# Keys and values of a cross attention loaded by half sequences in a ring of four, from the self attention on

## The diff under test

Keys and values stay in the same two buffers, now allocated from the layer-0 MLP on, but are loaded in halves of 750 keys (6 tiles): four halves make a ring, each with a semaphore of its own. The first four halves are issued in the block of the self attention. In the cross attention the half n (4 to 15) is issued when the products of half n - 4 are done, and TensorE waits at every sixth tile for its half. The nine expert loads are issued one by one behind the halves 4 to 12, in another order (the router's weights fifth instead of first).

```diff
--- before.py
+++ after.py
@@ -1447,6 +1447,11 @@
         slopes = [(2.0 ** (-2.0 ** -(np.log2(H) - 3))) ** (i + 1) for i in range(H)]
         with nc.Block() as block:
 
+            @block.sync
+            def _(sp):
+                for n in range(4):
+                    load_half(sp, k, n)
+
             @block.gpsimd
             def _(pool):
 
@@ -1581,8 +1586,7 @@
         w, bqk, rows_of, rs, mask_i = k.c1_weights
         q_T = sb("c1_qT", [128, C2, TOKENS])
         q_heads = sb("c1_qheads", [128, C2, 8, TOKENS])
-        k_T = sb("c1_kT", [128, 2, C2, S])
-        v = sb("c1_v", [KP, 2, TILES, H, HD + 1])
+        k_T, v = k.c1_kv
         clipped = sb("c1_clipped", [KP, 2, H * T])
         probs = sb("c1_probs", [KP, 3, H * T])
         attend = sb("c1_attend", [KP, 2, KT])
@@ -1592,9 +1596,8 @@
         ctx_T = sb("c1_ctxT", [128, C2, TOKENS])
         delta = sb("c1_delta", [TP, TT, D])
         ps = ctx.enter_context(nc.psum_tensor("c1_ps", [128, 8, 512], F32))
-        s = k.sems("c1", "experts l0 l1 q q_sb q_heads zero attend scored "
+        s = k.sems("c1", "experts q q_sb q_heads zero attend scored "
                    "clip exp pv link acc_sb turned rows merged ctx_out y rs var2 std2 " + NORM_SEMS)
-        loaded = [s["l0"], s["l1"]]
         y = ps[0:TP, 0:2, :].rearrange("p b (t n) -> p (b t) n", n=D)
 
         def sequences(engine, tile, later=(), at_end=()):
@@ -1639,19 +1642,14 @@
 
             @block.sync
             def _(sp):
-                def load(b, parity):
-
-                    if not (isinstance(b, int) and b < 2):
-                        sp.wait_ge(s["pv"], b * TILES - TILES)
-                    sp.dma_start(k_T[:, parity], k.k1_T.rearrange("(c p) n -> p c n", p=128)[
-                        :, :, bass.ds(b * S, S)]).then_inc(loaded[parity], 16)
-                    sp.dma_start(v[:, parity].rearrange("p t h e -> p t (h e)"), k.v1.rearrange(
-                        "(t p) n -> p t n", p=KP)[:, bass.ds(b * TILES, TILES), :]).then_inc(loaded[parity], 16)
-                load(0, 0)
-                load(1, 1)
-                load_experts(sp, k, d, s["experts"])
-                for b in range(2, B):
-                    load(b, b % 2)
+                def load(n):
+                    sp.wait_ge(s["pv"], (n - 3) * HALF_TILES)
+                    load_half(sp, k, n)
+
+                for n in range(4, 2 * B):
+                    load(n)
+                    if n - 4 < EXPERT_LOADS:
+                        load_expert(sp, k, d, s["experts"], n - 4)
                 sp.wait_ge(s["experts"], 16 * EXPERT_LOADS)
 
             @block.tensor
@@ -1679,10 +1677,10 @@
 
                 def tile(b, parity, i):
                     n = b * TILES + i
-                    if i == 0:
-                        pe.wait_ge(loaded[parity], 32 + (b - parity) * 16)
-                        if isinstance(b, int) and b == 0:
-                            pe.wait_ge(s["q_heads"], C2)
+                    if i % HALF_TILES == 0:
+                        pe.wait_ge(k.half_loaded[2 * parity + i // HALF_TILES], 32 * (b // 2 + 1))
+                    if n == 0:
+                        pe.wait_ge(s["q_heads"], C2)
                     since(pe, s["clip"], n, 2)
                     for c in range(C2):
                         for a in range(2):
@@ -1849,6 +1847,7 @@
     k.c1_weights = (sb(cross, "c1_w", [128, 2, C2, D]), sb(cross, "c1_bqk", [128, 2, C2]),
                     {n: sb(cross, f"c1_{n}", [KP, D]) for n in ("bo", "gamma", "beta")},
                     sb(cross, "c1_rs", [TP, 1]), sb(cross, "c1_maski", [KP, KT], I32))
+    k.c1_kv = (sb(cross, "c1_kT", [128, 2, C2, S]), sb(cross, "c1_v", [KP, 2, S // KP, H, HD + 1]))
     k.a1_weights = (sb(own, "a1_w", [128, 3, C2, D]), sb(own, "a1_wo", [128, C2, D]),
                     sb(own, "a1_bqk", [128, 2, C2]), sb(own, "a1_bv", [TP, D]), sb(own, "a1_bo", [TP, D]))
 
@@ -1873,6 +1872,21 @@
     return 7 + 5 + len(rows_of)
 
 
+HALF = S // 2
+HALF_TILES = HALF // KP
+
+
+def load_half(sp, k, n):
+
+    k_T, v = k.c1_kv
+    parity, half = n // 2 % 2, n % 2
+    keys, tiles = slice(half * HALF, (half + 1) * HALF), slice(half * HALF_TILES, (half + 1) * HALF_TILES)
+    sp.dma_start(k_T[:, parity, :, keys], k.k1_T.rearrange("(c p) n -> p c n", p=128)[:, :, n * HALF:(n + 1) * HALF])\
+        .then_inc(k.half_loaded[n % 4], 16)
+    sp.dma_start(v[:, parity, tiles].rearrange("p t h e -> p t (h e)"), k.v1.rearrange("(t p) n -> p t n", p=KP)[
+        :, n * HALF_TILES:(n + 1) * HALF_TILES, :]).then_inc(k.half_loaded[n % 4], 16)
+
+
 def expert_weights(nc, ctx, k):
 
     sb = lambda n, sh: ctx.enter_context(nc.sbuf_tensor(n, sh, F32))
@@ -1880,14 +1894,19 @@
                  sb("f1_wd", [128, EC + SC, D]))
 
 
-def load_experts(sp, k, d, loaded):
+def load_expert(sp, k, d, loaded, i):
+
     wr, wgu, sgu, wd = k.experts
-    sp.dma_start(wr[:], d["f1_wr"].rearrange("(c p) n -> p c n", p=128)).then_inc(loaded, 16)
-    for i in range(2):
+    if i < 2:
         sp.dma_start(wgu[:, i], d["f1_Wgu"][i].rearrange("(c p) n -> p c n", p=128)).then_inc(loaded, 16)
-        sp.dma_start(sgu[:, i], d["f1_Sgu"][i].rearrange("(c p) n -> p c n", p=128)).then_inc(loaded, 16)
-    sp.dma_start(wd[:, 0:EC, :], d["f1_Wd"].rearrange("(c p) n -> p c n", p=128)).then_inc(loaded, 16)
-    for n in range(EC, EC + SC):
+    elif i < 4:
+        sp.dma_start(sgu[:, i - 2], d["f1_Sgu"][i - 2].rearrange("(c p) n -> p c n", p=128)).then_inc(loaded, 16)
+    elif i == 4:
+        sp.dma_start(wr[:], d["f1_wr"].rearrange("(c p) n -> p c n", p=128)).then_inc(loaded, 16)
+    elif i == 5:
+        sp.dma_start(wd[:, 0:EC, :], d["f1_Wd"].rearrange("(c p) n -> p c n", p=128)).then_inc(loaded, 16)
+    else:
+        n = EC + i - 6
         at = (n - EC) * 128
         sp.dma_start(wd[0:size(n), n, :], d["f1_Sd"][at:at + size(n), :]).then_inc(loaded, 16)
 
@@ -2067,6 +2086,8 @@
                 expert_weights(nc, ctx, k)
             if n in (2, 5):
                 k.renew_sems()
+            if n == 2:
+                k.half_loaded = [k.sem(f"c1_half{i}") for i in range(4)]
             sublayer(nc, k, d)
```

## The computation

```python
# x (8, 56, 256), ctx_2048 (8, 1500, 256), 16 heads of 16
x = _layernorm(x + _L1_attn_ref(x, ...))
# _L1_xattn_ref:
q = _nan_clean(proj(hs, Wq, bq, S))
k = _nan_clean(proj(at, Wk, bk, T))      # at = ctx_2048
v = _nan_clean(proj(at, Wv, bv, T))
scores = jnp.einsum('bhsd,bhtd->bhst', q, k) / scale
scores = jnp.clip(scores, -50.0, 50.0)
scores = jnp.where(attend, scores, -10000.0)
scores = jnp.clip(scores, -50.0, 50.0)
probs = jax.nn.softmax(scores, axis=-1)
...
ctx = jnp.einsum('bhst,bhtd->bhsd', probs, v)
delta = _layernorm-like(rs * (ctx @ Wo.T + bo)) * ln_gamma + ln_beta
x = _layernorm(x + delta)
x = _layernorm(x + _L1_ffn_ref(x, ...))  # 8 experts of 176, a shared one of 352
```

## The kernel as it stood

| | |
|---|---|
| median of 3 runs | 2118.14 us (2116.51 to 2120.32) |
| the profiled execution, its own time | 2118.8 us |
| its span | 2116.8 us |
| TensorE matmul (PE) busy | 1850.5 us, 87% |
| VectorE (DVE) busy | 1388.2 us, 66% |
| ScalarE (ACT) busy | 1100.3 us, 52% |
| TensorE waiting for c_v in the layer-1 cross attention | 41.2 us in 7 waits, the longest 17.8 us |
| scores of a tile, eight matmuls (L1690) | 349 ns each (median) |
| HBM read and written | 89.78 MB, 38.55 MB |

### One profiled run, no edit

One profiled execution on the slowest core, in us unless ns is written; L12 is line 12 of the kernel. 1 busy time (PEld: TensorE's weight loads), 2 busy tenths in 40 slices (PEclk: granted clock), 3 DMA queues, 4 the chain that ended last, 5 costly groups with the idle time before them and its releaser, 6 DMA issues. The chain is left out here.

```text
span 2116.8 us, 38630 instructions
## 1 busy us (share of the span) xinstructions
PE 1850.5 (87%) x15222; PEld 984.8 (47%) x15222; DVE 1388.2 (66%) x2437; ACT 1100.3 (52%) x1573; POOL 968.3 (46%) x1021
## 2 busy tenths in 40 slices
PE   7986999869989999999999999999996594888678
PEld 3575888634433333333333333333332393666444
DVE  1444777759988888888888888888211352565522
ACT  2251566544256666666666656666774252555411
POOL 1001455469556667666667767677784100000000
PEclk9997999869989999999999999999998656899889
DMA  5002444674411221211112111100110103543000
GB/s 206 1 1 60 116 121 117 141 119 125 124 37 32 45 48 27 43 42 33 42 27 48 38 32 40 43 24 16 41 41 11 58 1 97 200 145 130 19 1 9
DMA packets 103179, 132.20 MB, mean 62 GB/s; under 512 B 8879, under 2 KB 94707, under 8 KB 102644
## 3 DMA queue, kind: packets, MB, share of 16 engines
q1 hardware_dynamic: 102148, 128.39, 22.9%
q10 hardware_dynamic: 864, 1.51, 0.2%
HBM read 89.78 MB, written 38.55 MB: 61 GB/s over the span
## 5 line engine op out<-in xcount | busy, mean ns | idle before, releaser
L1094 DVE TENSOR_REDUCE c_top<-c_ps 128x1 f32<-128x500 f32 x1344 | 827.4, 670 | 122.5 <-PE c_ps L855 97.6
L777 POOL TENSOR_SCALAR c_values<-c_values 125x896 f16<-125x896 f32 x768 | 719.7, 937 | 334.0 <-ACT c_values L1283 301.1
L1283 ACT ACTIVATE c_values<-c_ps 125x896 f32<-125x896 f32 x768 | 660.7, 915 | 352.2 <-PE c_ps L923 351.8
L935 PE MATMUL c_ps<-c_values,c_total 125*32 125x448 f32 x3072 | 369.3, 552 | 1.5 <-POOL c_values L777 1.5
L855 PE MATMUL c_ps<-kx,c_qx 64*128 64x500 f16 x1152 | 305.5, 387 | 21.1 <-DVE c_top L1094 11.1
L923 PE MATMUL c_ps<-c_qx,kx 64*125 64x448 f16 x1536 | 269.8, 362 | 4.1 <-ACT c_values L1283 3.9
L855 PEld LDWEIGHTS c_ps<-kx,c_qx 64*128 64x128 f16 x1152 | 76.0, 93 | 267.0 <-DVE c_top L1094 176.6
L797 PE MATMUL c_ps<-shared_w,c_rows 128*125 128x256 f32 x768 | 186.4, 386 | 0.0
L1775 DVE TENSOR_SCALAR c_clipped<-c_ps 125x896 f32<-125x896 f32 x96 | 104.0, 1089 | 89.8 <-PE c_ps L1690 88.1
L797 PEld LDWEIGHTS c_ps<-shared_w,c_rows 128*125 128x125 f32 x768 | 147.6, 192 | 25.1 <-issue 0.4
L1926 POOL MEMSET f_select<- 8x1408 f32 x1 | 1.3, 1261 | 335.6 <-POOLq L66 335.6
(11 more groups left out here) (274 smaller groups left out, 2089.4 us busy)
## 6 DMA issues: line engine op xcount, KB each, us to landing
c_rows<-in_ctx_T SPq DMA_DIRECT2D x96, 250.0 KB, 5.3
kx<-k_parts SPq DMA_DIRECT2D x192, 93.8 KB, 3.8
v<-c_halves SPq DMA_DIRECT2D x48, 265.6 KB
c_v<-v SPq DMA_DIRECT2D x8, 1593.8 KB
k_parts<-c_parts SPq DMA_DIRECT2D x48, 250.0 KB, 2.6
k_T<-c_kback SPq DMA_DIRECT2D x48, 250.0 KB
c_kT<-k_T SPq DMA_DIRECT2D x8, 1500.0 KB
f_wgu<-in_f_Wgu SPq DMA_DIRECT2D x2, 1408.0 KB, 10.5
```

The costliest lines, as they stand in the source:

```text
L777: nc.gpsimd.tensor_scalar(probs[:, n % SLOTS], expo[:, n % SLOTS], ROUND_AT, 1.0, ALU.add, ALU.mult).then_inc(s["rounded"], 1)
L935: nc.tensor.matmul(ps[32 * g:32 * g + 32, 3, 0:TOKENS], total[:], expo[:, n % SLOTS, g % 2, :], start=(at == 0), stop=False, skip_group_ch ...
L1094: nc.vector.tensor_reduce(top[:, pair % 2, tile, at:at + 1], ring(n)[:, 0:BLOCK], AX.X, ALU.max)\
L1283: nc.scalar.activation(expo[:, n % SLOTS], ps[0:KP, 4 + 2 * (n % 2):6 + 2 * (n % 2), 0:TOKENS], ACT.Exp, scale=UNSCALE, bias=LN255).then_i ...
```

## Measured

New time over old: 0.9825, so faster.

| | before | after |
|---|---|---|
| median | 2119.23 us (2116.51 to 2122.23, 4 runs) | 2082.51 us (2080.4 to 2083.44, 4 runs) |
| ratio of the times | | 0.9825, 95% interval 0.9808 to 0.9842 |
| span of the profiled execution | 2116.8 us | 2081.5 us |
| the block's first matmul to the first tile | 22.8 us | 11.0 us |
| first tile of the first to first tile of the eighth sequence | 173.1 us | 148.0 us |

The kernel became 36.7 us faster. In the two traces the difference of the spans is 35.3 us: 11.8 us at the first tile, 25.1 us between the first and the eighth sequence, 0.3 us behind it, less 1.9 us by which the block happened to begin later (1772.22 against 1770.33 us; 1.6 of it was already there at the start of the self attention, whose own time changed by less than 0.3 us).

The account below looks back on a forecast made before the run. In the layer-1 cross attention, TensorE during tiles and the key and value loads at sequence borders were taken to limit in turn. 2118.1 - 34 (waits inside) - 12 (first tile) = 2072 us, range 2063 to 2084.

Parts of the forecast that it names:

- The first tile: Start of the layer-1 cross attention: with loads begun in the self attention, it waits only for ScalarE's masked queries; 12 us gained.
- The waits inside the sequences: Seven cross-attention sequences: a ring of four halves asks for data one and a half sequences ahead; 34 us gained.
- The 4.2 us that the forecast left in: First cross-attention sequence, 23.4 us with a 2.84 us issue gap: 4.2 of 38.3 us not counted as gain.
- The other side named by the forecast: Self attention and eight sequences: delayed instruction fetch, some twenty gaps, 57 us lost, about 2129 us; slower given 0.02.

## Looking back

### Why the prediction was right, and where one term was too large

**The whole: right.** The prediction was 2072 us, between 2063 and 2084; the kernel took 2082.51 us instead of 2119.23. It lies near the upper end, mainly because of one term.

**The main cause of the gain.** Before, the load of a whole sequence was issued only 4 to 5.5 us into the sequence before it and took 19.4 us, about as long as the sequence itself (19.2 us), so TensorE stood idle 2.6 to 6.7 us at each border and then ran its first tiles at the lower clock (granted 0.50 from 1843.40 to 1846.00, after the 6.7 us wait); 17.8 us more went at the first tile. Loading in half sequences from the self attention on cut both: 5.96 us are left at the first tile and 7.2 us of waits for values. With only the early start (two whole sequences loaded in the self attention) the kernel took 2098.44 us, 21.1 us less than the 2119.58 us of the kernel before timed beside it: 11.9 us at the first tile and 7.7 in the seven sequences, that is from the first tile of the first sequence to that of the eighth. The ring of four halves, with the expert loads between them, brought the rest: the seven sequences fell from 165.4 us to 148.0, and the waits for values from 3 to 4 us at nearly every border to four, 7.2 us together.

**The first tile: 12 us forecast, 11.8 measured.** It now waits 5.96 us for ScalarE's masked queries, as read from the trace before.

**The self attention is not slowed.** 6.3 MB are now loaded during it, and it took less than 0.3 us longer. The danger that continuous traffic brings some twenty issue gaps did not come true in this kernel: two gaps, 2.9 us.

**The waits inside the sequences: 34 us forecast, 25.1 measured. This term was too large.** The forecast took the seven sequences from 173.1 to about 139 us; they took 148.0. It said that the traffic just keeps up and that the expert weights use up the lead of the ring, but put nothing for it into the sum. With the same ring and the nine expert loads moved behind the last half, the seven sequences took 136.5 us and the kernel 2072.00 us, with no wait for values at all. So the missing 9 to 11 us are the expert weights' (5.3 MB, one load behind each of nine of the twelve halves): all but the first of their issues took 9 to 14 us instead of 0.4, halves went out late, and in the fifth sequence (25.7 us instead of 19.2) the ring ran dry, with a wait of 4.17 us at its end and a slow restart in the sixth (21.9 us). The 4.2 us that the forecast left in for an issue gap in the first sequence were not lost there (19.3 us instead of 23.4); a gap of 2.53 us came in the third instead (22.0 us). Of the 10.5 us by which the kernel took longer than forecast, 8.9 are this term's; the block also began 1.9 us later, 1.6 of it ahead of the self attention.

**Why loads are slow at all.** The forecast suspected that a few of the transfer engines are at their limit. The values' transfer on 125 partitions runs at 121 GB/s with a share of 0.3 to 0.35, the keys' on 128 at 415 GB/s and 0.9. With the values cut into 112 and 13 partitions, they too come in bursts at a share of 0.9, and in the kernel before that cut alone brought 2085.04 us instead of 2119.58; with the cut at 115 and 10, and otherwise the same transfers, the share stays at 0.3 between the keys. The page "DMA: Bandwidth & Descriptors" of the Trainium skill, section "Why a DMA increments its semaphore by 16 and not by 1", says that a transfer uses the largest number of engines up to 16 that divides the slowest dimension of both sides. By that rule 125 and 115 give 5, and 112 gives 16; the shares measured here agree, 0.3 to 0.35 against 5 of 16, which is 0.31.

**The other side named by the forecast was real, though not in this kernel.** It was that continuous traffic holds up TensorE's instructions. With the values cut into 112 and 13 partitions and the change otherwise as it is, the waits for values vanish, but 12.9 us of gaps marked "issue" come, in which TensorE waits for nothing that the profile names, and the kernel takes 2084.47 us, no better than the 2082.51 without the cut. With the expert loads behind the last half as well, the cut at 112 and 13 takes 2081.97 us with 9.5 us of such gaps, the cut at 115 and 10 takes 2069.16 us with 2.4. The trace bears out the mechanism: TensorE's instructions come in packets of 16 KB on a queue of their own (one to about 260 instructions, by their count in a stretch of 80 us), every "issue" gap over 0.3 us in the tiles of the eight kernels ends 1.3 to 1.6 us after a packet of it has landed, and that packet was late, 5.8 to 9.8 us after the one before, behind a burst that kept the engines over nine tenths busy. Where the values come in at a share of 0.3, the packets keep a distance of 4 to 6 us and no gap comes (80.00 of 80 us busy).

### What to carry to other kernels

Once a load is issued early enough, do not also make it faster: in this kernel of many short instructions, values that dribbled in on few transfer engines under TensorE's work cost nothing (80.00 of 80 us busy), while the same bytes in bursts on all of them cost 10.1 us in 87. Where the load is still in the way, the faster one pays: the kernel before gained 34.5 us by the cut alone. Put transfers with a late deadline, such as the next stage's weights, behind the last load of the running stage, not between its loads: that alone was worth 10.5 us here. And when loads and tiles take nearly the same time per step, a ring only lends its lead; add up all bytes of the stretch, not only those of the ring, before counting the waits as gone.

### What the runs showed of the hardware

- The number of partitions of a transfer sets how many transfer engines it uses: values on 125 or 115 partitions moved some 121 to 125 GB/s at a share of 0.3 to 0.35, values on 112 some 220 to 300 GB/s and keys on 128 about 415 GB/s, both at 0.9.
- TensorE's instructions come in packets of 16 KB on a queue of their own (q8), and a burst of data on all transfer engines delays them. The "issue" gaps of 0.4 to 2.8 us in the tiles end 1.3 to 1.6 us after such a packet has landed: with the expert loads last, 7 gaps with the values cut at 112 partitions, and 2 with the cut at 115, these two while the expert weights streamed at a share of 0.86.
- An issue on SyncE's queue takes 0.36 us when no load is under way, and behind others up to 13.67 us after the change and 19.48 us before it; what stands behind it in the same queue goes out late.
- After a wait of 3 to 4 us TensorE runs at a granted clock of 0.50 for a while, with 1.86 us for eight score matmuls instead of 1.02, so a wait costs more than its length: the 4.17 us wait was followed by about 2.7 us lost in the next three tiles.
